# Expert slots in one region per expert with running ranks, routing and scatter by 512 tokens, tile rows loaded singly, normalising on ScalarE

## The diff under test

- Each expert has a region of 1,024 rows of its own in `xs`, so a slot is the expert's start plus a running rank and needs no count of the experts before it. `xs` grows from 2,944 to 9,088 rows per sequence, all of it cleared beforehand, and a row has 130 columns instead of 129 (the last tells the first choice from the second).
- Choosing, ranks and slots are done for each group of 512 tokens; the tables and GpSimd's program are reordered to fit. The scatters go in parts of 8 indirect DMAs, that of the third group before the first 8 placements and that of the fourth after them.
- A tile's 128 rows are loaded by a DMA of their own, at an address read from a table (23 for each sequence instead of 3). `output_rows` has four operations instead of one and stands in the tile loop at t = 2.
- The second copy of the normalised rows (`copy_again`) is gone, and ScalarE normalises instead of VectorE.
- TensorE reads one expert number per tile, six tiles ahead, instead of 15 at a time. The ten matmuls that filled TensorE's time after OT are gone.

```diff
-XR = D + 1
-CHUNKS = [(0, 4), (4, 10), (10, ST)]
+XR = D + 2
+REGION = N
+REGION_ROWS = E * REGION + (E - 1) * P
+EMPTY_ROWS = N + ST * P
+PAIRS = (ST + 1) // 2
+ZERO_RUNS = 5
+ZERO_RUN = REGION_ROWS * XR // P // ZERO_RUNS
 HALF = 12
 WARM_UP = 17
-STAY_WARM = 10
 Y_PLACES = 26
 QUAD = 4
-BATCH = 15
-PEELED = 2 * QUAD
+AHEAD = 6
+FIRST_PLACED = 8
+PEELED = 3 * QUAD
...
+START = [("xT", 0), ("xT", 1), ("sT", 0), ("sT", 1), ("e", 0), ("V", 0), ("V", 1), ("G", 0), ("xT", 2), ("e", 1)]
+FIRST_USES = 6
+BEFORE = {8: [("X2", 0)], 9: [("OT", 1)], 10: [("R", 0)], 12: [("X2", 1)], 13: [("OT", 2)]}
+AFTER = {0: [("sT", 2), ("xT", 3)], 1: [("sT", 3), ("AV", 0)], 2: 3 * [("AV", 0)], 3: 2 * [("AV", 0)] + [("e", 2)],
+         4: 2 * [("AV", 0)] + [("G", 1)], 5: [("V", 2), ("OT", 0), ("AV", 1)], 6: 3 * [("AV", 1)],
+         7: 2 * [("AV", 1)] + [("V", 3)], 8: [("LG", 0)] + 2 * [("AV", 1)] + [("e", 3)], 9: [("AV", 2)],
+         10: 3 * [("AV", 2)], 11: 2 * [("AV", 2)], 12: [("LG", 1)] + 2 * [("AV", 2)], 13: [("R", 1), ("AV", 3)],
+         14: 3 * [("AV", 3)], 15: 4 * [("AV", 3)]}
+
+EARLY = [("X2", 2), ("OT", 3), ("LG", 2), ("R", 2)]
+LATE = {1: [("X2", 3)], 3: [("LG", 3)], 6: [("R", 3)]}
...
+            def load_w13(e):
                 sp.dma_start(stage[:, e % 4, :], w13[:, e, :]).then_inc(w13_in[e % 4], 16)
-                if e == 3:
-                    sp.dma_start(w2s[:], w2).then_inc(w2_in, 16)
-                    sp.wait_ge(zero_ready, 1)
-
-                    for b in range(NB):
-                        sp.dma_start(xs[b].rearrange("(n p) d -> p n d", p=P),
-                                     zero[:].unsqueeze(1).to_broadcast([P, ST, XR])).then_inc(xs_zeroed[b], 16)
+
+            def clear(b):
+                flat = xs[b].rearrange("r d -> (r d)").rearrange("(p k n) -> p k n", k=ZERO_RUNS, n=ZERO_RUN)
+                sp.dma_start(flat, zeros.unsqueeze(1).to_broadcast([P, ZERO_RUNS, ZERO_RUN])).then_inc(xs_zeroed[b], 16)
+
+            for e in range(4):
+                load_w13(e)
+            sp.wait_ge(zeros_ready, 1)
+            clear(0)
+            for e in range(4, E):
+                sp.wait_ge(w13_split, e - 3)
+                load_w13(e)
+            clear(1)
+            for b in range(NB):
+                sp.wait_ge(xs_zeroed[b], 16)
+            sp.dma_start(w2s[:], w2).then_inc(w2_in, 16)
 
             def load_rows(b):
                 drained(sp, ("AV", 2 + b))
+                sp.wait_ge(table_ready, b + 1)
+                _, first = nc.values_load_multi_w_load_instructions(
+                    off[0:1, b * ST:(b + 1) * ST], engines=[mybir.EngineType.SP], min_val=0, max_val=REGION_ROWS - P,
+                    skip_runtime_bounds_check_because="the table counts at most 23 tiles")
                 sp.wait_ge(scattered[b], 16 * K * NT)
-                for k, (a, z) in enumerate(CHUNKS):
-                    sp.dma_start(rows_in[b][:, a:z, :], xs_tiles[b][:, a:z, :]).then_inc(rows_loaded[b][k], 16)
+                for t in range(ST):
+                    sp.dma_start(rows_in[b][:, t, :], xs[b][bass.ds(first[t], P), :]).then_inc(rows_loaded[b][t // 2], 16)
 
             load_rows(0)
...
             def inv_std(n):
 
                 pool.wait_ge(mv_ready, n + 1)
+                nc.gpsimd.tensor_scalar(shift[:, grp(n % GROUPS)], mv[:, grp(n % GROUPS), 0], -1.0, None, ALU.mult)
                 link(nc.gpsimd.tensor_scalar(rstd[:, grp(n % GROUPS)], mv[:, grp(n % GROUPS), 1], EPS, None, ALU.add))
-                nc.gpsimd.tensor_tensor(rstd[:, grp(n % GROUPS)], rstd[:, grp(n % GROUPS)], mhalf[:], ALU.pow).then_inc(rstd_ready, 1)
+                link(nc.gpsimd.tensor_tensor(rstd[:, grp(n % GROUPS)], rstd[:, grp(n % GROUPS)], mhalf[:], ALU.pow))
+                nc.gpsimd.tensor_tensor(shift[:, grp(n % GROUPS)], shift[:, grp(n % GROUPS)], rstd[:, grp(n % GROUPS)],
+                                        ALU.mult).then_inc(rstd_ready, 1)
...
-            def scatter(b):
-
-                pool.wait_ge(slots_ready, b + 1)
-                pool.wait_ge(xs_zeroed[b], 16)
-                for t in range(NT):
-                    pool.wait_ge(again_ready, GB * b + t // GT + 1)
+            def scatter(g, first, end):
+
+                b = g // GB
+                if first == 0:
+                    pool.wait_ge(slots_ready, g + 1)
+                    pool.wait_ge(xs_zeroed[b], 16)
+                for t in range(g * GT + first, g * GT + end):
                     for k in range(K):
-                        src = xn_again[b][:, t, :] if k == 1 else xn[:, b * NT + t, :]
                         nc.gpsimd.indirect_dma_start(
-                            xs[b][:, :], bass.IndirectOffsetOnAxis(ap=slots[:, b, k, t:t + 1], axis=0),
-                            src, None).then_inc(scattered[b], 16)
-
-            def place_outputs(b):
+                            xs[b][:, :], bass.IndirectOffsetOnAxis(ap=slots[:, b, k, t % NT:t % NT + 1], axis=0),
+                            xn[:, t, :], None).then_inc(scattered[b], 16)
+
...
             mean_field(0)
-            split_w13(0)
             split_v(0)
             split_v(1)
+            mean_field(1)
+            split_w13(0)
             add_global(0)
-            split_w13(1)
-            mean_field(1)
-            split_w13(2)
+            for e in range(1, 4):
+                split_w13(e)
             split_v(2)
-            split_v(3)
-            add_global(1)
-            split_w13(3)
             split_w13(4)
             residual(0)
             inv_std(GROUPS)
+            split_v(3)
+            add_global(1)
+            split_w13(5)
+            split_w13(6)
             residual(1)
-            split_w13(5)
             inv_std(GROUPS + 1)
-            split_w13(6)
+            scatter(0, 0, GT)
             split_w13(7)
-            scatter(0)
+            scatter(1, 0, 2)
             inv_std(GROUPS + 2)
+            scatter(1, 2, GT)
             inv_std(GROUPS + 3)
-            scatter(1)
-            for b in range(NB):
-                place_outputs(b)
+            scatter(2, 0, GT)
+            place_outputs(0, 0, FIRST_PLACED)
+            scatter(3, 0, GT)
+            place_outputs(0, FIRST_PLACED, ST)
+            place_outputs(1, 0, ST)
...
+            def normalise(n):
+                act.wait_ge(rstd_ready, n + 1)
+                for j in range(GT):
+                    i = (n % GROUPS) * GT + j
+                    ins = nc.scalar.activation(xn[:, i, 0:D], xt[:, i, :], ACT.Identity, bias=shift[:, i:i + 1],
+                                               scale=rstd[:, i:i + 1])
+                ins.then_inc(xn_ready, 1)
...
+            evacuate("xT", 0)
+            normalise(1)
+            for kind, n in START[1:FIRST_USES]:
                 evacuate(kind, n)
+            normalise(2)
             softmax_exp(0)
-            evac_G(0)
+            normalise(3)
+            for kind, n in START[FIRST_USES:]:
+                evacuate(kind, n)
...
                 if i == 7:
-                    tanh(0)
-                if i == 8:
+                    normalise(GROUPS)
+                if i == 9:
                     tanh(1)
+                if i == 11:
+                    normalise(GROUPS + 1)
+                if i == 13:
+                    gate_softmax_exp(0)
+                    tanh(2)
+                if i == 15:
+                    normalise(GROUPS + 2)
                 for kind, n in AFTER.get(i, []):
                     evacuate(kind, n)
-                if i == 8:
-                    copy_again(0)
-                if i in (6, 7, 13):
-                    evac_oT({6: 0, 7: 1, 13: 2}[i])
...
-            def normalise(n):
-                dve.wait_ge(rstd_ready, n + 1)
...
+            def choose_first(g):
+
+                rows = rows_of_group(g)
+                tag = xn[:, grp(g), D + 1]
                 wait_misc(dve, ("LG", g))
+                logits = misc(("LG", g))[:, 0:GT * E].rearrange("p (t e) -> p t e", e=E)
+                link(nc.vector.tensor_reduce(col(0), logits, AXX, ALU.max))
+                nc.vector.tensor_tensor(less_max[:, rows, :], logits, bc(col(0)), ALU.subtract
+                                        ).then_inc(bank_free(("LG", g)), 1)
+                drained(dve, ("LG", g))
+                dve.sem_inc(gate_sub, 1)
...
+            def place(g):
+
+                b, rows = g // GB, rows_of_group(g)
+                wait_misc(dve, ("R", g))
                 dve.wait_ge(sg_ready, NB)
+                bank = misc(("R", g))
+                slot = bank[:, 0:GT * E].rearrange("p (t e) -> p t e", e=E)
+                ins = nc.vector.tensor_tensor(prod[:, :, 0:GT, :], hot[:, :, rows, :],
+                                              slot.unsqueeze(1).to_broadcast([P, K, GT, E]), ALU.mult)
+                if g % GB < GB - 1:
+                    ins.then_inc(bank_free(("R", g)), 1)
+                    drained(dve, ("R", g))
+                else:
+                    link(ins)
```

(171 more changed lines are left out.)

184 lines of the change are left out of this document (60 added, 124 removed).

## What the kernel has to compute

```python
x = x + attn(layernorm(x))
x = x + ffn(layernorm(x))

def attn(x):                       # x: 2 x 1024 x 128
    s = x @ W_spin.T + b_spin
    g = mean(s, axis=1) @ W_global.T
    e = s @ W_J.T
    a = softmax(e @ s.T / sqrt(128))
    return tanh(beta * (s + g + a @ s))

def ffn(x):                        # every token goes to its best 2 of 8 experts
    scores = softmax(x @ gate_w.T)
    top_scores, sel = top_k(scores, 2)
    for each token n and each chosen expert e:
        h = silu(x[n] @ w1[e]) * (x[n] @ w3[e])      # 256 wide
        out[n] += top_scores[n, e] * (h @ w2[e])
```

## Baseline

| what | value |
|---|---|
| time before, median of 3 runs | 218.69 us (218.35 to 218.89) |
| span of the profiled execution | 216.4 us |
| PE busy | 173.3 us (80%) |
| DVE busy | 137.0 us (63%) |
| POOL busy | 118.1 us (55%) |
| ACT busy | 102.6 us (47%) |

### Its profile

One profiled execution on the slowest core, in us unless ns is written; L12 is line 12 of the kernel. 1 busy time (PEld: TensorE's weight loads), 2 busy tenths in 40 slices (PEclk: granted clock), 3 DMA queues, 4 the chain that ended last, 5 costly groups with the idle time before them and its releaser, 6 DMA issues.

```text
span 216.4 us, 3561 instructions
## 1 busy us (share of the span) xinstructions
PE 173.3 (80%) x1071; PEld 142.6 (66%) x1071; DVE 137.0 (63%) x408; ACT 102.6 (47%) x254; POOL 118.1 (55%) x137
## 2 busy tenths in 40 slices
PE   8679759999998599998179989979999399996000
PEld 3348548999986488994157768858887388885000
DVE  2878976965649989795344775545555135587323
ACT  2145638555547464652045346646565136665022
POOL 1586902694037703777520057777777777777600
PEclk9999979999999999999755699999999769999555
DMA  6999960101000000111290001115811127123253
GB/s 214 378 258 183 169 126 3 48 5 48 0 0 3 2 0 15 49 49 54 75 241 0 0 24 52 49 61 149 232 59 53 49 78 226 52 73 107 75 185 108
DMA packets 19759, 19.22 MB, mean 89 GB/s; under 512 B 1856, under 2 KB 16832, under 8 KB 19616
## 3 DMA queue, kind: packets, MB, share of 16 engines
q1 hardware_dynamic: 15872, 12.37, 23.2%
q0 software_dynamic: 2496, 5.13, 7.4%
q10 hardware_dynamic: 1376, 1.52, 2.2%
HBM read 9.80 MB, written 9.21 MB: 88 GB/s over the span
## 4 chain that ended last, share of the span: by engine, by line
PE 50%; DVE 20%; POOL 13%; issue 8%; DMA 5%; ACT 2%; POOLq 1%; ACTq 0%; DVEq 0%
PE S L1133 9%; POOL xs L399 7%; DVE x_normed L619 6%; PE S L1120 4%; PE S L1118 4%; PE S L1119 4%; PE PT L1125 4%; POOL placed L409 4%; PE PT L1003 3%; DVE pT_lo L651 3%; PE PT L1103 3%; PE MI L945 2%; DMA sT_hi<-placed 2%; PE MI L937 2%; DVE neg_max L644 2%
## 5 line engine op out<-in xcount | busy, mean ns | idle before, releaser
L409 POOL DMA_INDIRECT placed<-probs_and_stage,output_rows x46 | 44.1, 959 | 14.0 <-issue 10.4
L852 DVE TENSOR_TENSOR x_normed_T<-x_normed_T,S 128x256 f32<-128x256 f32 x46 | 19.3, 420 | 26.7 <-ACT x_normed_T L545 26.7
L1133 PE MATMUL S<-w_rows,probs_and_stage 128*128 x184 | 30.9, 293 | 6.0 <-issue 4.9
L1133 PEld LDWEIGHTS S<-w_rows,probs_and_stage 128*128 128x128 f32 x184 | 25.5, 200 | 11.1 <-issue 8.7
L399 POOL DMA_INDIRECT xs<-x_normed,slots x16 | 15.8, 986 | 29.6 <-DVE slots L749 25.3
L553 ACT COPY probs_and_stage<-PT 128x256 f32<-128x256 f32 x46 | 17.2, 374 | 23.4 <-PE PT L1125 23.4
L651 DVE TENSOR_TENSOR pT_lo<-PT,pT_hi 128x512 fp32r<-128x512 f32 x32 | 20.6, 682 | 8.1 <-ACT pT_hi L477 8.1
L545 ACT ACTIVATE x_normed_T<-S 128x256 f32<-128x256 f32 x46 | 17.7, 385 | 16.3 <-PE S L1120 16.2
L477 ACT CAST pT_hi<-PT 128x512 fp32r<-128x512 f32 x32 | 17.4, 590 | 15.4 <-PE PT L1003 15.3
L1118 PE MATMUL S<-w_hi,e_hi 128*128 x46 | 23.8, 517 | 0.0
L644 DVE TENSOR_REDUCE neg_max<-S 128x1 f32<-128x1024 f32 x16 | 19.5, 1217 | 2.6 <-PE S L939 2.3
(11 more groups left out here) (126 smaller groups left out, 383.4 us busy)
## 6 DMA issues: line engine op xcount, KB each, us to landing
xs<-zero SPq DMA_DIRECT2D x2, 1483.5 KB, 21.2
probs_and_stage<-w SPq DMA_DIRECT2D x8, 256.0 KB, 5.7
pT_lo<-xs SPq DMA_DIRECT2D x2, 838.5 KB, 6.7
w_rows<-w SPq DMA_DIRECT2D x1, 1024.0 KB, 8.5
s_tokens<-placed SPq DMA_DIRECT2D x4, 256.0 KB, 3.9
out<-x_tokens SPq DMA_DIRECT2D x8, 128.0 KB
sT_hi<-placed ACTq DMA_DIRECT2D x4, 256.0 KB, 3.9
pT_lo<-xs SPq DMA_DIRECT2D x2, 387.0 KB, 4.4
```

What stands on the lines that cost most here:

```text
L409: nc.gpsimd.indirect_dma_start(placed[b][:, :], bass.IndirectOffsetOnAxis(ap=dest[:, i:i + 1], axis=0), y[:, i % Y_PLACES, :], None).then_ ...
L1133: ins = pe.matmul(S[:, 1, u * GW:u * GW + D], hT[:, u, k * P:(k + 1) * P], w2s[:, bass.ds(e, 1), k, :].rearrange("p a n -> p (a n)"), star ...
```

## Timing with the edit

Slower: a run takes 3.4% more time than it did.

| what | before | after |
|---|---|---|
| time, median of 4 runs each | 218.52 us (217.16 to 218.89) | 225.34 us (224.44 to 226.11) |
| ratio after to before | | 1.0345, 95% interval 1.0286 to 1.0404 |
| span of the profiled execution | 216.4 us | 224.3 us |
| PE busy | 173.3 us | 175.8 us |
| DVE / ACT / POOL busy | 137.0 / 102.6 / 118.1 us | 135.1 / 112.3 / 121.5 us |

What follows compares the result with a forecast made beforehand. It took the second half as bound by GpSimd's late inv_std, delaying the tile loop, then its remaining scatters and placements. Last placement near 194 us plus 12 us gave 206 us of span; with 2.3 us more, 208.5 us, range 202 to 216.

Steps and rivals of the forecast that it cites:

- the normalising of sequence 1 comes 7 to 8 us earlier: Before the expert tile loop: with group 0 scattered during attention, sequence 1 would be normalised 7 to 8 us earlier.
- sequence 0 is written perhaps 2 us earlier: GpSimd's scatters: group 0 is scattered while attention still runs, so sequence 0 would be written perhaps 2 us earlier.
- normalising on ScalarE may give attention 2 us: Attention: moving 14.1 us of normalising from VectorE to the idler ScalarE might gain 2 us.
- the single row loads take 11 us and VectorE waits for them at tile 2: Expert tile 2: 23 loads at 0.47 us issue each take 11 us, eating most of the earlier start.
- the batch reads cost 8 us and single reads 3: Tile loop: batch reads of 3.38 and 1.5 us, plus about 3 us lowered clock, go; single reads cost 3 us back.
- only 8 scatters between the last slots and the placements: GpSimd: only 8 scatters would lie between the last slots of sequence 1 and the remaining placements.
- The sum: Whole kernel: last placement near 194 us, 12 us behind it, 2.3 us of time over span, given as 208.5 us.
- The rival on the slower side, 221 us: Tile loop: no earlier start, 0.25 us per tile for 46 tiles, 4 us at tile 20; slower given 0.10.

## Review

### Why the prediction was wrong

The main cause of the slowdown is that the expert tile loop starts later, 10.3 us in the profiled executions, and two paths hold it there together.

The first is the order of work at the seam, the stretch from the last attention tiles to the first expert tiles. Ahead of the last two pT_lo, the low parts of the attention weights without which TensorE cannot finish attention, VectorE builds the table of tiles, the gate values and the statistics of group 2. TensorE runs X2 of group 2 (transposes for its gate) ahead of OT of group 3 (transposes of its attention output). VectorE chooses experts for group 2 ahead of the residual of group 3, and ScalarE normalises group 3 ahead of the first expert tile. The second path is VectorE's wait, at expert tile 2, for 23 single row loads.

With the order alone put back the kernel took 222.43 us, against 225.90 us of the changed kernel on the same chip. On another chip, where the kernel before took 218.25 us, it took 224.98 us with the row wait alone moved to tile 5, no gain, and 218.56 us with both, ratio 1.0032 (0.9950 to 1.0115). So with both mended the excess is gone within the measurement, although regions, routing by group, row loads, single reads and ScalarE's normalising all stayed. That is a balance and not a kernel as before: in its profile tile 0 still came at 119.03 us instead of 116.43 and tile 11 2.9 us late, and the stretch from tile 11 to 45 (1.1 us shorter) and the part behind the loop (2.5 us shorter) paid for it. Even without the two paths, none of the 10 us that were forecast appeared.

Point by point:

- **Step: the normalising of sequence 1 comes 7 to 8 us earlier, because GpSimd is free earlier.** This step failed first. It took for granted that the statistics would be ready when GpSimd was. Those of group 2 ended at 103.22 us instead of 97.62, and group 2 was normalised from 105.3 us instead of 106.2; group 3 from 121.7 us instead of 113.1. The last pT_lo of attention began at 103.13 us instead of 94.41. The new order had put 3.1 us of table and 3.3 us of gate values, residual and statistics on VectorE ahead of it: with these moved back by themselves it began at 96.85 us, and tile 0 came at 121.3 us instead of 126.7. The diff showed these lines; I looked at what GpSimd was freed of and not at what was put before the last attention tiles on VectorE.
- **Step: sequence 0 is written perhaps 2 us earlier.** It was written 5.6 us later: the last of its scatters ended at 110.3 us instead of 104.7. The first scatter began at 83.61 us, hardly before the 84.31 us of the old one, because GpSimd takes its program in order and first had `inv_std` of group 1, whose statistics ended at 80.9 us. Then it stopped twice in the middle: 2.0 us for a split of weights (`split_w13(7)`), and for `inv_std` of group 2, 2.5 us of waiting for VectorE's statistics and 2.1 us of work.
- **Step: normalising on ScalarE may give attention 2 us.** On balance it gave none. Alone in the kernel before it made the first row maximum 4.3 us later (21.40 us against 17.06) and left the end of attention where it was (94.34 us against 94.41), and it cost 2.4 us of time, ratio 1.0150 (1.0096 to 1.0204). At the seam the activation is the slower form: four took 1.65 us against 1.1 us. The Trainium skill, page "ScalarE: Activation LUTs", section "What ACT_TABLE_LOAD costs", gives an activation 186 ns plus 0.833 ns for each column, about 93 ns for each pointer operand, and an overlap of about 93 ns back to back; with scale and bias as pointers that is an estimate of 479 ns for one and 1.64 us for four, and this trace agrees with 483 ns and 1.65 us.
- **Step: the single row loads take 11 us and VectorE waits for them at tile 2.** The mechanism was right and the size nearly: 23 issues, each 0.52 us after the one before, from 112.0 to 124.2 us. What was missed is that this wait runs beside the other path and not behind it. In the changed kernel the rows are in by the time VectorE gets to tile 2, so the wait costs nothing there, and it shows, as 4.13 us, only when the order is put back.
- **Step: the batch reads cost 8 us and single reads 3.** The first size was right, the second too small. Between the two kernels tiles 11 to 45 went from 58.8 us to 57.6, a gain of 1.2 us and not 5. With batch reads put back in the changed kernel they took 60.5 us, so the reads by themselves gained 2.9 us, and something else in the changed loop cost 1.7 us. A tile away from the batch reads took 1.68 us with single reads, 1.54 us in the same kernel without, and 1.49 us before, so that an estimate for a single read is 0.14 us, or 5 us over 34 tiles. The kernel with batch reads took 227.09 us, ratio 1.0468 against 1.0345, so single reads are no cause of the slowdown.
- **Step: only 8 scatters between the last slots and the placements.** Right: behind the loop the kernel got 3.3 us back. It could not matter more, since GpSimd now waited for tiles: its last placement ended at 212.6 us, where 194 us was forecast.
- **The sum.** Its terms, 194, 12 and 2.3 us, make 208.3 and not 208.5 us, which changes nothing.
- **The rival on the slower side, 221 us**, had a start no earlier than before and reads of 0.25 us for each tile. The start was no earlier, but 8 to 10 us later than the rival had it, and the tiles lost about 0.2 us each. Its third piece, late row loads of sequence 1 at tile 20, did not come: no step near tiles 20 to 23 is over 2.1 us. So its nearness to 225.34 us is in part luck.

Low clock took a part in the first path. After TensorE had stood 3.61 us for pT_lo, the last 24 matmuls of attention were issued every 0.21 us against 0.12 us before, and took 5.5 us instead of 3.1. Their stretch by the windows of the changed kernel (us, busy of PE, PEld, DVE, ACT and POOL, granted clock, DMA share, GB/s):

```profile
104.50:109.50 5.00, 5.00 (x23) 5.00 (x24) 0.00 (x0) 1.65 (x4) 3.85 (x6) 0.50 0.08 27
```

The granted clock is 0.50, the 1.2 GHz level, where the kernel before had 1.00 from 95 to 99 us; VectorE has no work at all there.

What stays open is which share of the first path belongs to VectorE's pieces, to the X2 and OT order, to the choosing of group 2 and to ScalarE's move. VectorE's pieces and ScalarE's move were undone one at a time (5.5 and 4.3 us at tile 0) and all four together (7.9 us); tile 0 of the unedited changed kernel itself moved by 1.6 us between two profiles, so these numbers do not divide it. That the medians of the first two moved less (3.5 and 2.7 us) than their spans (5.1 and 3.6 us) comes from the profiled executions: that of the changed kernel was the slowest of its four (226.11 us against a median of 225.34), and that with VectorE's pieces moved the fastest (221.22 against 221.84).

### What to carry to other kernels

When a change moves work from one engine to another or splits it into parts, write down for every engine in turn what now stands in its program ahead of the last instruction of the stage that ends; a queue that runs in order passes each such piece on to all the others. Two late paths can hide each other: a wait that costs nothing in the trace (the row wait, here) can be the bound as soon as the other is mended, so a repair that brings less than its trace promised is the place to look for the second path. The Trainium skill, page "DMA: Bandwidth & Descriptors", section "Rules for kernel authors", says to issue a DMA early and wait for its semaphore late. The move of the wait by three tiles is that rule, and this case agrees: the kernel went from 222.4 to 218.6 us once the first path was out of the way, while the same move before that brought nothing clear of noise (ratio 1.0331 against 1.0298 and 1.0345 without it).

### What was not expected of the hardware

- One register read for every tile is not free for TensorE, though it is made six tiles ahead: a tile took 1.68 us with it and 1.54 us in the same kernel with the batch reads put back. Reading 15 at a time cost 1.7 us once and about 6 us the other time, 3.4 to 3.8 us of it standing, and the rest lower clock behind it (granted clock 0.50 from 171 to 173 us in the kernel before).
- SyncE issued the row loads at nearly one pace: the 23 of 65 KB took 12.2 us, 0.52 us apart, and the three of 258 to 839 KB before the change 1.52 us, 0.42 and 0.55 us apart. The two are not the same inside: a load at an address from a register shows 0.33 us of issue and two register operations of 0.03 to 0.04 us ahead of it, so that no run here tells what the register or the size costs.
